# Perceiver block on eight cores: mask loaded second, first batch's keys and values as plain fp32 products, query blocks on two engines

**Trace summary.** How to read it: one execution, slowest core, us unless ns; L and a number is a source line. 1 busy time by engine, 2 the same in 40 slices (tenths; PEclk the granted TensorE clock), 3 DMA queues, 4 the chain that set the end, 5 groups by cost and what they waited for, 6 DMA issues and landing times.

```text
span 87.1 us, 1948 instructions; the slowest of 8 cores (82.7 to 87.1 us)
## 1 busy us (share of the span) xinstructions
PE 73.0 (84%) x784; PEld 48.0 (55%) x784; DVE 43.0 (49%) x150; ACT 31.3 (36%) x83; POOL 12.5 (14%) x23
## 2 busy tenths in 40 slices
PE   4940994899999999997577929998799999999960
PEld 2301981599779787886436703563365225458630
DVE  1225165343764936945855999767485013005040
ACT  0506217092593682812001394741207325202000
POOL 6030924600070000000003360000200000000000
PEclk9997555555999999999999999999999999999998
DMA  1969999999999993000059999999999999800001
GB/s 20 191 189 291 310 304 337 353 316 342 357 342 350 339 361 162 4 0 0 8 192 357 275 278 327 324 309 309 331 357 335 346 339 395 342 15 8 0 0 60
DMA packets 4050, 20.63 MB, mean 237 GB/s; under 512 B 453, under 2 KB 969, under 8 KB 1866
## 3 DMA queue, kind: packets, MB, share of 16 engines
q1 hardware_dynamic: 3610, 19.91, 69.3%
q10 hardware_dynamic: 432, 0.60, 2.8%
HBM read 20.38 MB, written 0.13 MB: 236 GB/s over the span
## 4 chain that ended last, share of the span: by engine, by line
PE 70%; DVE 17%; DMA 7%; issue 2%; ACT 1%; SPq 0%; DVEq 0%
PE kvb L346 13%; DMA wk<-in_wk 7%; PE scores L346 6%; PE tb L409 4%; PE scores L611 4%; PE scores L592 4%; PE kvb L611 4%; PE scores L398 3%; PE scores L341 3%; PE obk L346 2%; PE obk L592 2%; PE kvb L592 2%; PE obk L425 2%; PE tb L346 2%; DVE rs L954 2%
## 5 line engine op out<-in xcount | busy, mean ns | idle before, releaser
L660 ACT ACTIVATE probs<-scored,nmax 128x257 f32<-128x257 f32 x16 | 8.0, 501 | 3.7 <-DVE nmax L846 3.7
L846 DVE CUSTOM_DVE_ANT_0 scored<-scores,mask_all 128x257 f32<-128x257 f32 x16 | 5.8, 421 | 1.4 <-PE scores L398 1.4
L341 PE MATMUL obk<-zeros 128*128 128x512 bf16 x14 | 4.9, 513 | 1.2 <-DVE zeros L825 1.2
L853 DVE COPY pT<-tb 128x512 f32<-128x512 f32 x4 | 2.8, 692 | 6.1 <-PE tb L409 6.1
L667 ACT ACTIVATE pT<-tb 128x512 f32<-128x512 f32 x4 | 2.4, 598 | 9.1 <-PE tb L409 9.1
L776 POOL TENSOR_TENSOR ctxL<-ctxT,ctxH 128x516 fp32r<-128x516 f32 x3 | 3.8, 1282 | 10.0 <-ACT ctxH L647 10.0
L409 PE MATMUL tb<-cst,probs 128*128 128x128 f32 x32 | 5.2, 294 | 0.0
L781 POOL TENSOR_TENSOR var<-mv,eps 128x1 f32<-128x1 f32 x3 | 0.6, 189 | 32.2 <-DVE mv L815 32.2
L341 PE MATMUL scores<-zeros 128*128 128x512 bf16 x16 | 4.1, 380 | 0.5 <-DVE total L819 0.5
L346 PE MATMUL kvb<-ctxH,wkH 128*128 128x258 f32 x8 | 2.6, 416 | 2.2 <-DVE wkL L834 2.2
L398 PE MATMUL scores<-kT,qblk 32*64 32x258 f32 x64 | 3.2, 465 | 1.4 <-DVE mask_all L878 1.4
(11 more groups left out here) (212 smaller groups left out, 158.5 us busy)
## 6 DMA issues: line engine op xcount, KB each, us to landing
w<-in_w SPq DMA_DIRECT2D x16, 1024.0 KB, 19.5
late<-in_late SPq DMA_DIRECT2D x1, 1288.0 KB, 11.4
ctxT<-in_ctx SPq DMA_DIRECT2D x3, 258.0 KB, 8.9
ctxT<-in_ctx ACTq DMA_DIRECT2D x1, 258.0 KB, 6.0
wk<-in_wk SPq DMA_DIRECT2D x1, 256.0 KB, 5.8
wq<-in_wq SPq DMA_DIRECT2D x1, 256.0 KB, 7.3
wv<-in_wv ACTq DMA_DIRECT2D x1, 256.0 KB, 7.5
cst<-in_consts SPq DMA_DIRECT2D x1, 225.0 KB, 8.2
```

The costliest lines, as they stand in the source:

```text
L341: mm(bank[:], zeros[:, 0:P], zeros[:], start=True, stop=True)
L660: A(probs[:, h, r % 2, 0:KEYS], scored[:, i % RING], ACT.Exp, bias=nmax[:, i:i + 1], scale=-1.0, accum_out=rsum[:, b, r:r + 1]).then_inc(a ...
L846: dve.tensor_tensor_reduce(scored[:, i % RING], sbk[r][:, 0:KEYS], mask_all[:, b, 0:KEYS], -1.0, 3e38, ALU.add, ALU.min, accum_out=nmax[:, ...
L853: dve.tensor_copy(pT[:, 0].rearrange("p g k n -> p (g k n)"), tb[0][:]).then_inc(dve_t.sem, 1)
```

**Old kernel.**

| | before |
|---|---|
| time, median of 2 runs | 89.94 us (89.18 to 90.7) |
| the profiled execution's own time | 88.95 us |
| its span on the slowest core (core 4) | 87.1 us, mean granted clock 0.917 |
| spans of all cores 0 to 7 | 86.7, 84.7, 85.1, 82.7, 87.1, 85.1, 83.6, 84.8 us |
| mean granted clock of core 3 | 0.979 |
| TensorE busy (core 4) | 73.0 us, 84% of the span |
| VectorE, ScalarE, GpSimd busy | 43.0, 31.3, 12.5 us |
| chain that ended last | TensorE 70%, VectorE 17%, DMA 7% |

**Computes.**

```python
h = _layernorm(x)                       # x: (32, 32, 256)
q = h @ Wq.T + bq                       # 16 heads of 16
k = ctx @ Wk.T + bk                     # ctx: (32, 257, 256)
v = ctx @ Wv.T + bv
att = jnp.einsum('bhqd,bhkd->bhqk', q, k) / sqrt(16)
att = jnp.where(mask == 0, -jnp.inf, att)
x = x + (softmax(att) @ v) @ Wo.T + bo
...                                     # self-attention with rope, then 8 experts, 8 tokens each
```

**Patch.** The mask is loaded second on its queue, and the selection table, the mask comparison and the four mask products come ahead of the keys. The keys and the values of batch 0 become plain fp32 products of the loaded tiles, without rounding and remainders; the first half of the values stands ahead of the scores of batch 0, the second half behind them. The blocks of the second half of the queries go to ScalarE, with the bias scaled ahead on GpSimd. Further products of zeros stand around the mask products. The rounding of wk, wv and of the contexts 1 and 2 moves behind in ScalarE's order.

```diff
...
@@ -282,7 +284,7 @@
             return (act_t if h else dve_t)(f"t{b}")
 
         def key_bank(b, c):
-            return (kvb, obk if b == 0 else sbk[1])[c]
+            return (obk if b == 1 else kvb, obk if b == 0 else sbk[1])[c]
 
         rope_bank = {"k0": sbk[0], "k1": sbk[1], "q0": sbk[2], "q1": kv[0]}
         other_bank, xin_bank = kv, (sbk[:2], tb)
@@ -297,9 +299,9 @@
         @block.sync
         def _(sp):
             sp.dma_start(x_sb[:], a["x"]).then_inc(d_x, 16)
+            sp.dma_start(mask_i, a["mask"]).then_inc(d_mask, 16)
             sp.dma_start(wk[:], a["wk"]).then_inc(d_wk, 16)
             sp.dma_start(wq[:], a["wq"]).then_inc(d_wq, 16)
-            sp.dma_start(mask_i, a["mask"]).then_inc(d_mask, 16)
 
             def load_context(b):
                 sp.dma_start(ctxT[:, b], a["ctx"][b]).then_inc(d_ctx[b], 16)
@@ -359,9 +361,9 @@
             def keys(b):
                 pe.wait_ge(*act_c(f"ctx{b}"))
                 for c in range(C):
-                    if c == 0:
-                        pe.wait_ge(*(dve_v(f"v{b - 2}") if b >= 2 else act_k("00")))
-                    else:
+                    if c == 0 and b >= 2:
+                        pe.wait_ge(*dve_v(f"v{b - 2}"))
+                    if c:
                         pe.wait_ge(*dve_max(f"m{NQ * (b - 1) + 1}"))
                     o = key_bank(b, c)[:, 0:KP]
                     product(o, key_terms(b, c), AHEAD)
@@ -378,7 +380,7 @@
                     o = kvb[:, kt * D:(kt + 1) * D]
                     terms = split_terms([z[:, b, :, kt * P:(kt + 1) * P] for z in ctx2], wv2)
                     product(o, terms, AHEAD)
-                    if b == 0 and kt == 0:
+                    if b == 1 and kt == 0:
                         pe.wait_ge(*pool_w("wvL"))
                     m = product(o, terms, REST)
                 m.then_inc(pe_v.sem, 1)
@@ -434,36 +436,48 @@
                 m.then_inc(pe_e.sem, 1)
 
 
+            def first_values(kt):
+                return product(kvb[:, kt * D:(kt + 1) * D], [(ctxT[:, 0, j, kt * P:(kt + 1) * P], wv[:, j]) for j in range(C)])
+
             pe.wait_ge(*dve_i("zeros"))
-            warm(obk, 9)
+            warm(obk, 10)
             pe.wait_ge(d_early, 16)
             pe.wait_ge(*dve_n[0]("xn"))
             turn([t[:, 0:P] for t in tb], xn1)
-
-            pe.wait_ge(*act_w("wkH"))
-            pe.wait_ge(*act_c("ctx0"))
-            pe.wait_ge(*dve_c("wkL"))
+            warm(obk, 2)
+
+            pe.wait_ge(*pool_m("zero"))
+            for b in range(B):
+                m = mm(sbk[b][:, 0:KP], pick[:, b], mask_0, start=True, stop=True)
+            m.then_inc(pe_m.sem, 1)
+            warm(obk, 2)
+
+            pe.wait_ge(d_wk, 16)
+            pe.wait_ge(d_ctx[0], 16)
             for c in range(C):
-                product(key_bank(0, c)[:, 0:KP], key_terms(0, c), AHEAD)
+                product(key_bank(0, c)[:, 0:KP], [(wk[:, j, c * P:(c + 1) * P], ctxT[:, 0, j]) for j in range(C)]
+                        ).then_inc(pe_k.sem, 1)
             pe.wait_ge(d_wq, 16)
             pe.wait_ge(*dve_xT("x1"))
             pe.wait_ge(*act_xT("x1"))
             for c in range(C):
                 product(tb[c][:, 0:P], [(wq[:, j, c * P:(c + 1) * P], xT1[:, j]) for j in range(C)]).then_inc(pe_q.sem, 1)
-            pe.wait_ge(*dve_c("ctx0"))
-            for c in range(C):
-                product(key_bank(0, c)[:, 0:KP], key_terms(0, c), REST).then_inc(pe_k.sem, 1)
-            pe.wait_ge(*pool_m("pick"))
-            for b in range(B):
-                m = mm(sbk[b][:, 0:KP], pick[:, b], mask_0, start=True, stop=True)
-            m.then_inc(pe_m.sem, 1)
-            pe.wait_ge(*dve_q("h11"))
+
+            pe.wait_ge(d_wv, 16)
+            pe.wait_ge(*act_k("00"))
+            first_values(0)
+            pe.wait_ge(*dve_q("h01"))
+            pe.wait_ge(*act_q("h11"))
             pe.wait_ge(*dve_i("mask"))
             for b in range(B):
                 scores(b)
+                if b == 0:
+                    first_values(1).then_inc(pe_v.sem, 1)
+                    pe.wait_ge(*act_w("wkH"))
+                    pe.wait_ge(*dve_c("wkL"))
                 if b < B - 1:
                     keys(b + 1)
-                if b == 0:
+                if b == 1:
                     pe.wait_ge(*act_w("wvH"))
                 if b == B - 1:
                     values(b)
@@ -483,7 +497,7 @@
                     for j in range(C):
                         mm(sbk[2][:, 0:D], over(bv[:, j], P, 1), wo[:, j], start=False, stop=False)
                 turn_probs(b, 0)
-                if b < B - 1:
+                if 0 < b < B - 1:
                     values(b)
                 turn_probs(b, 1)
 
@@ -669,18 +683,21 @@
             act.dma_start(cst[:, 0:EARLY], a["consts"][:, 0:EARLY]).then_inc(d_early, 16)
             act.dma_start(ctxT[:, 0], a["ctx"][0]).then_inc(d_ctx[0], 16)
             act.dma_start(wv[:], a["wv"]).then_inc(d_wv, 16)
+            act.wait_ge(*pe_x("x1"))
+            A(xT1[:, 1], tb[1][:, 0:P], ACT.Copy).then_inc(act_xT.sem, 1)
             act.wait_ge(d_wk, 16)
             A(wkH, wk[:], ACT.Copy).then_inc(act_w.sem, 1)
-            context(0)
-            act.wait_ge(*pe_x("x1"))
-            A(xT1[:, 1], tb[1][:, 0:P], ACT.Copy).then_inc(act_xT.sem, 1)
-            act.wait_ge(d_wv, 16)
-            A(wvH, wv[:], ACT.Copy).then_inc(act_w.sem, 1)
             act.wait_ge(d_early, 16)
             keys(0, 0)
             keys(0, 1)
+            act.wait_ge(*pool_m("bias"))
+            act.wait_ge(*pe_q("q1"))
+            for h in range(2):
+                A(qblk[:, 1, :, h], tb[1][:, 0:P].rearrange("p (b q) -> p b q", b=B), ACT.Identity, bias=bq1[:, h:h + 1],
+                  scale=k_("pairhead")[:, h:h + 1]).then_inc(act_q.sem, 1)
             context(1)
-            context(2)
+            act.wait_ge(d_wv, 16)
+            A(wvH, wv[:], ACT.Copy).then_inc(act_w.sem, 1)
             for b in range(B):
                 exps(b, 0)
                 exps(b, 1)
@@ -690,6 +707,8 @@
                 exps(b, 3)
                 if b < B - 1:
                     keys(b + 1, 1)
+                if b == 0:
+                    context(2)
                 turned(b)
                 if b == 0:
                     context(3)
@@ -782,15 +801,17 @@
                 pool.wait_ge(*pool_n(f"var{n}"))
                 TT(rstd[:, n:n + 1], var[:, n:n + 1], power[:], ALU.pow).then_inc(pool_n.sem, 1)
 
+            pool.wait_ge(d_early, 16)
+            pool.tensor_copy(pick, over(k_("ident")[0:B, 0:B], P, 2)).then_inc(pool_m.sem, 1)
+            TT(bq1[:], over(bq[:, 1], 2, 1), k_("pairhead"), ALU.mult).then_inc(pool_m.sem, 1)
             pool.wait_ge(*pool_i("power"))
             deviation(0)
             pool.wait_ge(d_mask, 16)
             pool.tensor_scalar(mask_0, mask_i, 0.0, None, ALU.is_equal).then_inc(pool_m.sem, 1)
-            pool.wait_ge(d_early, 16)
-            pool.tensor_copy(pick, over(k_("ident")[0:B, 0:B], P, 2)).then_inc(pool_m.sem, 1)
+            context(1)
             pool.wait_ge(*act_w("wvH"))
             TT(wvL, wv[:], f32(wvH), ALU.subtract).then_inc(pool_w.sem, 1)
-            for b in range(1, B):
+            for b in range(2, B):
                 context(b)
             pool.wait_ge(d_cst, 16)
             pool.tensor_copy(causal8[:].rearrange("p (h k) -> p h k", h=8), over(k_("causal"), 8, 1)).then_inc(pool_w.sem, 1)
@@ -832,8 +853,6 @@
             dve.tensor_copy(xT1[:, 0], tb[0][:, 0:P]).then_inc(dve_xT.sem, 1)
             dve.wait_ge(*act_w("wkH"))
             TT(wkL, wk[:], f32(wkH), ALU.subtract).then_inc(dve_c.sem, 1)
-            dve.wait_ge(*act_c("ctx0"))
-            TT(ctxL[:, 0], ctxT[:, 0], f32(ctxH[:, 0]), ALU.subtract).then_inc(dve_c.sem, 1)
 
             def maximum(b, r):
                 i = NQ * b + r
@@ -868,14 +887,13 @@
                 dve.wait_ge(*dve_r(f"rinv{b}"))
                 TT(rep_r[:, :, b], over(k_("rep"), NQ, 1), over(rinv[:, b], S, 2), ALU.mult).then_inc(dve_r.sem, 1)
 
-            dve.wait_ge(d_early, 16)
-            for c in range(C):
-                dve.wait_ge(*pe_q(f"q{c}"))
-                for h in range(2):
-                    TS(qblk[:, c, :, h], tb[c][:, 0:P].rearrange("p (b q) -> p b q", b=B), bq[:, c:c + 1],
-                       k_("pairhead")[:, h:h + 1], ALU.add, ALU.mult).then_inc(dve_q.sem, 1)
             dve.wait_ge(*pe_m("mask"))
             TS(mask_all, scores_all[:, :, 0:KP], MASKED, None, ALU.mult).then_inc(dve_i.sem, 1)
+            dve.wait_ge(d_early, 16)
+            dve.wait_ge(*pe_q("q0"))
+            for h in range(2):
+                TS(qblk[:, 0, :, h], tb[0][:, 0:P].rearrange("p (b q) -> p b q", b=B), bq[:, 0:1],
+                   k_("pairhead")[:, h:h + 1], ALU.add, ALU.mult).then_inc(dve_q.sem, 1)
             dve.wait_ge(d_cst, 16)
             pairmask = k_("pairmask")
             for b in range(B):
```

(12 more changed lines are left out.)

**Predicted.** TensorE was taken to bound the kernel, at the lower clock on the slowest core. 16.2 + 64.4 gave 80.6 us of span; 1.9 us more as time gave 82.5, and 1.5 us for low clock 84.0 us, range 82.0 to 87.2.

**After the run.** New time over old: 1.0706, so slower.

| | before | after |
|---|---|---|
| time, median | 90.6 us (88.26 to 91.95, 10 runs) | 94.84 us (94.09 to 95.34, 11 runs) |
| ratio after to before | | 1.0706, 95% interval 1.0615 to 1.0797 |
| span of the slowest core in the profile | 87.1 us (core 4) | 92.3 us (core 7) |

The change makes the kernel slower. Every time after lies above every time before, and the medians are 4.7% apart. The ratio of 1.07 takes only executions in which neither die was over 1% behind the other and the time was within 1.5% of the kernel's fastest. The forecast was 84.0 us. The cores of one execution after the change differ by more than ten microseconds; this is the profile's list of spans and mean granted clocks.

A forecast was written before the change was run, and what follows sets the result against it.

The forecast's parts named there:

- The gain in the first stage: Up to the second scores of core 4: first scores at about 11.2 us instead of 15.48, second at about 15.5.
- the waits for the rounding and for the mask: Ahead of first keys and scores: TensorE idle 2.19 us for the remainder of wk, 1.37 us for the mask; both go.
- full clock through the first keys: Keys of batch 0: full clock expected on most cores, keys from about 7.7 us, taking about 1.7 us at 2.4 GHz.
- The forecast's wait of 0.7 us for late roundings and remainders: Roundings of context 2 and the remainder on GpSimd come late and cost some 0.7 us of waiting.
- the last term of the sum: Second scores to end: 64.4 us as on cores 3 and 4 before, with 1.5 us added for low clock.
- the remaining 64.4 us: From second scores to the end: cores 3 and 4 both needed 64.4 us before, taken over unchanged.
- one short stretch of low clock: The slowest of eight cores still meets one, as core 3 did before; 1.5 us added.
- The reversal named in the forecast: Plain products of batch 0: late operand, clock falls, they run at 1.2 GHz, 91.5 us; slower by over 2% given 0.03.
- Its third more for plain products than for three terms: Plain fp32 products of batch 0: a third more columns than three rounded terms, named as a cost at 1.2 GHz.

**Why the prediction was wrong.**

**Main cause.** The plain fp32 products of the first batch's keys and values, run at full speed on real data (1.14 us for the first four, granted clock 1.00), set off a hold of TensorE at 0.81 of full speed from about 12.5 us to the end; whether they do it alone or only with the first scores right behind them is open. Where the times before and after were taken, 37 of 52 pairs of neighbouring cores (0 and 1, 2 and 3, 4 and 5, 6 and 7) were held so over 13 executions. With the changed kernel on another chip 13 of 16 pairs were held and the time was 94.83 us; the same kernel with a tile of zeros as the loaded operand of these products had none held from there on in 20 pairs and took 87.78 us; with rounded terms in their place and the filling products kept there were none in 24 pairs and 90.32 us; the kernel before took 88.61 us there. On the slowest core of the profile the gain up to the second scores was 5.15 us (17.55 against 22.70 us), and the part behind them grew by 10.35 us, 9.5 of which are the difference to a core of the same execution that kept full clock there (by an estimate 1.3 of them in a stretch at 0.5 between 37 and 42 us, which that core did not have).

**The gain in the first stage was read rightly, a little too large.** The forecast had the waits for the rounding and for the mask leave the path and full clock through the first keys; it put the first scores at 11.2 us and the second at 15.5 us. On a core with full clock they came at 12.03 and 16.66 us: the plain products started at 8.13 us and not at 7.7 us, as wk landed later; the keys took 1.85 us (8.13 to 9.98) where 1.7 had been taken; and the scores waited for the query blocks of VectorE (0.51 us on their weight load). From the first to the second scores it took 4.63 us, not 4.2. The forecast's wait of 0.7 us for late roundings and remainders was there (0.32 us for the remainder of context 2 on TensorE's row, and 0.33 us more for the maxima), and from the second scores on that core took 65.2 us against 64.4 + 0.7.

**The step that failed is the last term of the sum.** It said that the remaining 64.4 us would stay as they were, and it allowed 1.5 us for one short stretch of low clock. It knew low clock as something that follows idleness: on the slowest core before, the fall to 0.5 came in a wait of 2.19 us. It took full clock and no idle time as pure gain. The measured part took 74.75 us on the slowest core, and the fall came while TensorE was busy: it worked for 2.00 of 2.00 us at 10 to 12 us, with the clock at 1.00, and the clock was 0.88 in the next two and then 0.81. With zeros loaded in the plain products none of 44 pairs on two chips was held from there on. The hold goes by pairs and not by whole dies: cores 6 and 7 had a mean of 0.82 to 0.83 and cores 4 and 5 of the same die 1.00 in the same execution, 9 of the 26 dies had one pair held and 14 both, and over all 20 executions of the changed kernel both neighbours were held in 50 of 80 pairs and never one alone.

**The reversal named in the forecast was another one.** It had an operand land late, the clock fall to half all the same and the plain products run at half speed, at 91.5 us. Half speed during these products was in fact the milder case: in the profiled execution the cores 1, 3 and 4, which took 1.93 us for the first four of them in place of 1.14, ended at 85.1 to 85.5 us, against 92.1 and 92.3 us of the held cores, and their pairs were not held at 0.81. The loss came the other way, at full speed. What the forecast calls 1.2 GHz shows at a granted clock of 0.50 as rounded records of 258 columns at 0.43 us for two, 1.2 columns a nanosecond (kernel before, core 1, 15.87 to 17.16 us); what it calls 2.4 GHz shows as plain products in half the time, 0.87 us for the second half of the keys on core 0 of the changed kernel against 1.72 us on core 1. Its third more for plain products than for three terms is there at half speed (1.72 us against three times 0.43, 1.29 us); at full speed it is a fifth (0.87 us against 0.73 us for the same half of batch 1 on core 0).

**What the filling products did.** Without the five added products of zeros, plain products kept, the kernel took 88.23 us, and none of 16 pairs was held; in the profile at least one core of each pair ran part of the plain products at half speed. That makes the fill look like a condition, since two of eight cores ran all the plain products at full speed there and seven of eight with the fill and zeros loaded, but it is not shown: the changed kernel was not run on that chip. The fill alone is not the cause: with more fill and rounded terms none of 40 pairs on two chips was held from the first stage on.

**What stays open.** With plain products for the keys alone 3 of 24 pairs were held, so the keys can be enough; whether the number of such products counts was not measured, as the changed kernel was not run on that chip. In each of the ten cores held early in a profile the fall came during the first scores, right behind the plain products. With zeros loaded these scores had other data, and with rounded terms 1.5 us of idle time stood ahead of them, so no run tells the plain products alone from plain products followed at once by real scores. The chip, or its state, counts too: on one chip the same changed kernel ran all cores at full clock through the plain products in its profile, none of 12 pairs was held over 3 executions, and it took 87.46 us beside one execution of 88.03 us of the kernel before. Whether it is the chip or its state was not tested. That both neighbours must run fast fits every profile (in all five held pairs both took 1.03 to 1.14 us for the first four plain products, and no pair with a core at 1.93 us was held early) but was not isolated.

**What to carry to other kernels.**

Before a rounded form of a product is traded for the plain one, or idle time is filled at full clock, look at the granted clock of all cores behind that place and not only at the stage itself: a start that got 5.15 us shorter cost 9.5 us in the rest. A comparison with zeros in one operand, at the same instructions, tells a loss that hangs on the data (94.83 against 87.78 us here) from one of waits or order. Run the control on the same chip as the experiments: the same kernel took 94.83 us on one chip and 87.46 us on another, beside 88.61 and 88.03 us of the kernel before.

**What was not expected of the hardware.**

- A hold at 0.81 of full speed outlives the products behind which it begins. It began at 12 to 13 us and was still there at 60 to 80 us on all ten held cores of the two profiles (0.81), through stages that in the kernel before ran at 1.00 (all cores, from 22 us on).
- The 0.81 also comes late, without the plain products of the first batch. In the expert stage, whose products are plain fp32 as well, cores at 1.00 fell to it between 65 and 67 us: both cores of one pair with rounded terms (spans of 86.6 and 86.3 us), of two pairs and of one pair in the two profiles with zeros loaded, and all eight cores with plain products for the keys alone (84.7 to 85.0 us, where cores of that kernel with a mean clock of 1.00 had 81.5 to 82.1 us in other executions). Again it was never one neighbour alone. The profile of the kernel before has no such fall.
- The granted clock in the rows is 1.00 at the start although TensorE is slow there. The first ten products of zeros, of 512 columns each, took 4.45 us; two more took 1.06 us on core 1 and 0.60 us on core 0. Core 1 took 1.93 us for its first four plain products where core 0 took 1.14. All of it has 1.00 in the row. A product's own duration is the safer sign.
- Zeros in the loaded operand alone were enough to keep the early fall away; the streamed operand was real data.
